# Embedding, selective scan and mixture of experts on one core: TensorE order of the image stage, embedding two segments ahead, step size and product in one tile, shift and product on GpSimd

## The edit

- In the image stage the second image product (`immul` 1) is put behind the first `image2`, and most of the embedding of the first text segment moves ahead of the norm of the image segment. The norm and the transposes of segment 1 move from beside segment 0 to ahead of the scan.
- The text of segments 3 and 4 is embedded one segment earlier than before (`embed_next`, at places 14 or 16 to 30), and the items beside segments 2 to 4 move to other places; the eight "down" items beside segments 3 and 4 are spread over places 0 to 8 instead of 0 to 4.
- `zed` and `dxs` become the two halves of `steps_in`, so that one transfer repeats both; `Bt` and `Ct` become the two halves of `bc`. 64 transfers into `dlt` and `dxr` become 32 into `repeated`, and 40 into `Bt` and `Ct` become 20 into `bc`, of the same bytes in all. A transfer of a half now starts when both the step size and the product are there.
- The shift of a norm is computed by GpSimd, behind the power, from a negated mean that VectorE writes with the statistics. The product `dx` of segments 1 to 4 is computed by GpSimd.

The diff, cut to its core:

```diff
-BEFORE = [("image", 1), ("gather", 4), ("image", 6), ("embed", 2), ("image", 4), ("norm1", 2), ("xtrans", 2),
-          ("embed", 2), ("zproj", 2), ("bcproj", 1), ("softplus", 6), ("embed", 4), ("delta", 4)]
-
-AHEAD = {"embed": (0, 5), "norm1": (5, 7), "xtrans": (7, 8), "zproj": (8, 10), "bcproj": (10, 11),
-         "softplus": (9, 12), "delta": (12, 14), "gather": (12, 28)}
-BEHIND = {"ytrans": (6, 8), "norm2": (9, 11), "second": (11, 14), "hidden": (14, 31)}
+BEFORE = [("image", 1), ("gather", 4), ("image", 5), ("embed", 2), ("image", 2), ("embed", 1), ("image", 3),
+          ("embed", 4), ("norm1", 2), ("xtrans", 2), ("zproj", 2), ("bcproj", 1), ("embed", 1), ("softplus", 6),
+          ("delta", 4), ("next_norm1", 2), ("next_xtrans", 4)]
+
+AHEAD = {"norm1": (3, 5), "xtrans": (6, 7), "zproj": (7, 9), "bcproj": (9, 10), "softplus": (8, 11), "delta": (11, 13)}
+BEHIND = {"ytrans": (6, 8), "norm2": (8, 10), "second": (10, 13)}
+LATER = {"gather": (8, 13), "embed_next": (14, 30)}
 PLANS = [
-    {"norm1": (0, 2), "xtrans": (2, 3), "zproj": (3, 5), "bcproj": (5, 6), "softplus": (4, 7), "delta": (7, 9),
-     "gather": (9, 16)},
-    {**AHEAD, **BEHIND},
-    {"down": (0, 4), **AHEAD, **BEHIND},
-    {"down": (0, 4), **AHEAD, **BEHIND},
-    {"down": (0, 4), **BEHIND},
+    {"zproj": (1, 3), "bcproj": (3, 4), "softplus": (2, 5), "delta": (5, 7), "gather": (8, 16)},
+    {"embed": (0, 5), "norm1": (5, 7), "xtrans": (7, 8), "zproj": (8, 10), "bcproj": (10, 11), "softplus": (9, 12),
+     "delta": (12, 14), "ytrans": (6, 8), "norm2": (9, 11), "second": (11, 14), "hidden": (14, 31),
+     "gather": (9, 14), "embed_next": (16, 30)},
+    {"down": (0, 4), **AHEAD, **BEHIND, **LATER, "hidden": (13, 31)},
+    {"down": (0, 8), **AHEAD, **BEHIND, "hidden": (13, 31)},
+    {"down": (0, 8), **BEHIND, "hidden": (13, 31)},
 ]
...
-        return [("imstats",), ("imnorm", 0), ("imnorm", 1), ("imtrans", 0), ("imtrans", 1), ("immul", 0), ("immul", 1),
-                ("image2", 0), ("place", 0), ("image2", 1), ("place", 1)]
+        return [("imstats",), ("imnorm", 0), ("imnorm", 1), ("imtrans", 0), ("imtrans", 1), ("immul", 0),
+                ("image2", 0), ("immul", 1), ("place", 0), ("image2", 1), ("place", 1)]
...
-            if s:
-                out["embed"] = embed(s)
+        if s == 0:
+            del out["norm1"], out["xtrans"]
+        if s == 1:
+            out["embed"] = embed(1)
         if s + 1 < B:
             out["gather"] = gather(s + 1)
+            if s:
+                out["embed_next"] = embed(s + 1)
         return out
 
...
-    before = take(BEFORE, {"gather": gather(0), "image": image(), "embed": embed(0), **prepare(0)})
+    before = take(BEFORE, {"gather": gather(0), "image": image(), "embed": embed(0), **prepare(0),
+                           "next_norm1": prepare(1)["norm1"], "next_xtrans": prepare(1)["xtrans"]})
...
-        zed = sb("zed", [P, DH, TXT], where=scan_mem)
-        dxs = sb("dxs", [P, DH, TXT], where=scan_mem)
+        steps_in = sb("steps_in", [P, DH, 2 * TXT], where=scan_mem)
         aux = sb("aux", [P, DH, TXT], where=scan_mem)
-        dlt = sb("dlt", [P, DH, NJ, TXT], where=scan_mem)
-        dxr = sb("dxr", [P, DH, NJ, TXT], where=scan_mem)
-        Bt = sb("Bt", [P, NQ, TXT], where=scan_mem)
-        Ct = sb("Ct", [P, NQ, TXT], where=scan_mem)
+        repeated = sb("repeated", [P, DH, NJ, 2 * TXT], where=scan_mem)
+        bc = sb("bc", [P, NQ, 2 * TXT], where=scan_mem)
...
-                    src = bc_rows[s, k].rearrange("(n q) t -> q n t", q=NQ)[q, :, 0:w]
-                    eng.dma_start(tile[:, q, 0:w],
-                                 src.unsqueeze(0).to_broadcast([32, NS4, w])).then_inc(bc_in[q], 16)
+                src = bc_rows[s, 0:2 * N * w].rearrange("(n q c) -> q n c", q=NQ, c=2 * w)[q]
+                eng.dma_start(bc[:, q, 0:2 * w],
+                              src.unsqueeze(0).to_broadcast([32, NS4, 2 * w])).then_inc(bc_in[q], 16)
...
                 w = WIDTH[s]
+                sp.wait_ge(delta_ready, s * DH + h + 1)
+                sp.wait_ge(dx_ready, s * DH + h + 1)
+                if s:
+                    n = last_step(s - 1, h)
+                    sp.wait_ge(decay_ready, n + 1)
+                    sp.wait_ge(bx_ready, n + 1)
                 for j in range(NJ):
-                    for src, ready, tile, arrived in ((zed, delta_ready, dlt, dlt_in), (dxs, dx_ready, dxr, dx_in)):
-                        if j == 0:
-                            sp.wait_ge(ready, s * DH + h + 1)
-                            if s:
-                                n = last_step(s - 1, h)
-                                sp.wait_ge(decay_ready if tile is dlt else bx_ready, n + 1)
-                        sp.dma_start(tile[:, h, j, 0:w],
-                                     src[32 * j:32 * j + 32, h, 0:w].unsqueeze(1).to_broadcast([32, NS4, w])
-                                     ).then_inc(arrived[h][j], 16)
+                    sp.dma_start(repeated[:, h, j, 0:2 * w],
+                                 steps_in[32 * j:32 * j + 32, h, 0:2 * w].unsqueeze(1).to_broadcast([32, NS4, 2 * w])
+                                 ).then_inc(steps_arrived[h][j], 16)
...
+                    if x[0] in ("stats1", "stats2"):
+                        pool.wait_ge(rstd_ready, norms[x])
+                        nc.gpsimd.tensor_tensor(shift_by[0:n, 0:cols], neg_mean[0:n, 0:cols], rstd[0:n, 0:cols],
+                                                ALU.mult).then_inc(shift_ready, 1)
+                elif x[0] == "dx" and x[1]:
+                    s, h = x[1:]
+                    pool.wait_ge(delta_ready, s * DH + h + 1)
+                    all_taken(pool, "xtrans", s)
+                    for j in range(NJ):
+                        pool.wait_ge(steps_arrived[h][j], 16 * s)
+                    nc.gpsimd.tensor_tensor(dxs(s, h), zed(s, h), xT[:, s % 2, h, 0:WIDTH[s]],
+                                            ALU.mult).then_inc(dx_ready, 1)
                 elif x[0] == "gather":
...
-            def stats(s):
+            def stats(x):
+                s = x[1]
                 n = rows_of(s)
+                k = normed_by[("norm" + x[0][-1], s)]
+                if k > 1:
+                    dve.wait_ge(shift_ready, k - 1)
                 ts = tiles_of(s)
                 for k, t in enumerate(ts):
                     last = v.bn_stats(stat[0:n, k, :], h_all[0:n, t, :])
@@ -1180,16 +1207,8 @@
                 for k in range(len(ts)):
                     last = v.bn_aggr(mv[0:n, k, :], stat[0:n, k, :])
                 link(last)
+                v.tensor_scalar(neg_mean[0:n, 0:len(ts)], mv[0:n, 0:len(ts), 0], -1.0, None, ALU.mult)
                 deviation(mv[0:n, 0:len(ts), 1], n, len(ts))
-
-            def shifts(x):
-                s = x[1]
-                n, cols = rows_of(s), len(tiles_of(s))
-                dve.wait_ge(rstd_ready, norms[("stats" + x[0][-1], s)])
-                if normed_by[x] > 1:
-                    dve.wait_ge(normed, normed_by[x] - 1)
-                v.scalar_tensor_tensor(shift_by[0:n, 0:cols], mv[0:n, 0:cols, 0], -1.0, rstd[0:n, 0:cols],
-                                       ALU.mult, ALU.mult).then_inc(shift_ready, 1)
 
...
-                    stats(s)
-                elif kind in ("norm1", "norm2"):
-                    shifts(x)
+                    stats(x)
                 elif kind == "delta":
                     s, h = x[1:]
                     w = WIDTH[s]
                     dve.wait_ge(log_ready, s * DH + h + 1)
-                    v.scalar_tensor_tensor(zed[:, h, 0:w], zed[:, h, 0:w], 0.0, aux[:, h, 0:w], ALU.max, ALU.add
+                    v.scalar_tensor_tensor(zed(s, h), zed(s, h), 0.0, aux[:, h, 0:w], ALU.max, ALU.add
                                            ).then_inc(delta_ready, 1)
-                elif kind == "dx":
+                elif kind == "dx" and x[1] == 0:
                     s, h = x[1:]
-                    w = WIDTH[s]
                     dve.wait_ge(delta_ready, s * DH + h + 1)
                     all_taken(dve, "xtrans", s)
-                    if s:
-                        for j in range(NJ):
-                            dve.wait_ge(dx_in[h][j], 16 * s)
-                    v.tensor_tensor(dxs[:, h, 0:w], zed[:, h, 0:w], xT[:, s % 2, h, 0:w], ALU.mult).then_inc(dx_ready, 1)
+                    v.tensor_tensor(dxs(s, h), zed(s, h), xT[:, s % 2, h, 0:WIDTH[s]], ALU.mult).then_inc(dx_ready, 1)
```

More of the change, by code:

```diff
@@ L252, in embed_scan_moe @@
         shift_by = sb("shift_by", [P, KT])
+        neg_mean = sb("neg_mean", [P, KT])
         shared_mem = ExitStack()
@@ L334, in embed_scan_moe @@
         sorted_x = nc.dram_tensor("sorted_x", (RT * P, DR), FP32).ap()
-        bc_rows = nc.dram_tensor("bc_rows", (SEGS, 2, N, TXT), FP32).ap()
+        bc_rows = nc.dram_tensor("bc_rows", (SEGS, 2 * N * TXT), FP32).ap()
         psum = ctx.enter_context(nc.psum_tensor("psum", [P, 8, 512], FP32))
```

(46 more changed lines are left out.)

## The program it belongs to

```python
def layernorm(x, eps=1e-5):
    return (x - mean(x, -1)) / sqrt(var(x, -1) + eps)

h = concatenate([image_tokens(x), text_embedding(x_txt)], axis=1)   # 4 x (37 + 512) x 256, float32

def selective_scan(x):                                  # N = 16 states for each of D = 256 channels
    A = -exp(A_log)
    B_in, C_in = x @ W_B.T, x @ W_C.T
    delta = softplus(x @ W_delta.T + b_delta)
    for t in range(549):                                # along the tokens of one batch row
        state = exp(delta[:, t, :, None] * A) * state + (delta[:, t] * x[:, t])[:, :, None] * B_in[:, t, None, :]
        y[:, t] = einsum('bdn,bn->bd', state, C_in[:, t]) + D_param * x[:, t]
    return y

h = h + selective_scan(layernorm(h))
h = h + shared_experts_and_top2_of_8(layernorm(h))      # SwiGLU, hidden size 512
```

## Where the time went without the edit

| | before |
|---|---|
| median of 3 runs | 801.97 us (801.75 to 802.33) |
| the profiled execution: time | 801.47 us |
| the profiled execution: span on the core | 799.7 us |
| granted TensorE clock, mean | 0.863 of full speed |
| busy: PE, DVE, ACT, POOL | 596.8, 458.3, 254.1, 342.3 us |
| chain that ended last: PE, DVE, issue | 49%, 17%, 16% of the span |
| PE busy of 36.0 us (50 to 86), clock | 14.11 us, 0.59 |
| DVE busy of 36.0 us (50 to 86, scan of segment 0) | 23.40 us |
| DVE busy of 88.0 us (86 to 174, segment 1) | 82.28 us |
| DVE busy of 94.0 us (174 to 268, segment 2) | 84.85 us |
| DVE busy of 98.0 us (268 to 366, segment 3) | 82.98 us |
| DVE busy of 104.0 us (366 to 470, segment 4 and the end of the scan) | 88.01 us |
| PE busy of 300.0 us (500 to 800, routed experts) | 267.65 us |

### Its profile

The page is one execution under the profiler, slowest core; times in us unless marked ns, Lnnn a source line. Parts: engine busy times, 40 slices in busy tenths (PEclk is TensorE's granted clock), DMA queues, the critical chain, the costliest instruction groups (busy, mean ns, idle before and its releaser), DMA issues.

```text
span 799.7 us, 8404 instructions
## 1 busy us (share of the span) xinstructions
PE 596.8 (75%) x2190; PEld 335.1 (42%) x2190; DVE 458.3 (57%) x680; ACT 254.1 (32%) x521; POOL 342.3 (43%) x337
## 2 busy tenths in 40 slices
PE   3633656366697766987469559983999999999993
PEld 2421423144232642326123145461556666665652
DVE  4247789998999878899959945510222222222220
ACT  0336474244642336433233311101222222222220
POOL 3015765564655534445444520773132333323232
PEclk9766786668799897999659879995999999999997
DMA  5034799124052330513400009932123232322321
GB/s 138 1 93 89 204 309 270 44 67 118 6 108 57 92 75 3 106 52 92 119 1 1 0 0 340 391 108 92 34 41 53 40 50 44 46 48 40 53 41 22
DMA packets 52655, 69.74 MB, mean 87 GB/s; under 512 B 7205, under 2 KB 34086, under 8 KB 52224
## 3 DMA queue, kind: packets, MB, share of 16 engines
q1 hardware_dynamic: 41630, 57.85, 26.2%
q0 software_dynamic: 8624, 10.36, 7.6%
q10 hardware_dynamic: 2354, 0.96, 0.5%
HBM read 35.35 MB, written 17.85 MB: 67 GB/s over the span
## 4 chain that ended last, share of the span: by engine, by line
PE 49%; DVE 17%; issue 16%; POOL 6%; ACT 6%; DMA 2%; DVEq 1%; ACTq 1%; SPq 1%; POOLq 0%
PE psum L862 17%; PE psum L881 8%; PE psum L833 7%; DVE ring L1157 5%; POOL sorted_x L656 4%; DVE ring L1145 4%; PE psum L763 3%; PE psum L871 2%; DVE gated L1293 2%; DVE tanh_h L1286 2%; PE psum L801 2%; PE psum L698 2%; PE psum L823 2%; PE psum L852 1%; PE psum L753 1%
## 5 line engine op out<-in xcount | busy, mean ns | idle before, releaser
L615 POOL TENSOR_TENSOR ring<-ring,Ct 128x512 f32<-128x512 f32 (+1 forms) x144 | 195.2, 1359 | 170.6 <-DVE ring L1157 155.1
L1157 DVE TENSOR_TENSOR_SCAN ring<-psum,after_image,ring 128x512 f32<-128x512 f32 x128 | 163.0, 1274 | 6.1 <-ACT psum L940 5.6
L940 ACT ACTIVATE psum<-dlt,a_neg 128x512 f32<-128x512 f32 (+1 forms) x160 | 99.3, 627 | 155.2 <-DVE ring L1157 155.0
L597 POOL DMA_INDIRECT out<-ry,aim x39 | 61.2, 1570 | 164.0 <-ACT ry L1080 156.3
L1145 DVE TENSOR_TENSOR ring<-dxr,Bt 128x512 f32<-128x512 f32 x128 | 109.0, 851 | 12.4 <-DVE gated L1293 7.4
L698 PE MATMUL psum<-ring,red 128*32 128x512 f32 (+1 forms) x320 | 50.0, 673 | 76.7 <-POOL ring L615 76.7
L1373 DVE TENSOR_TENSOR rgate<-rsilu,psum 128x512 f32<-128x512 f32 x39 | 26.8, 688 | 129.4 <-PE psum L862 129.4
L823 PE MATMUL psum<-x2T,w1s 128*128 128x512 f32 (+1 forms) x160 | 76.9, 609 | 5.1 <-DVE tanh_h L1286 5.1
L862 PE MATMUL psum<-w1r,xgT 128*128 x156 | 75.6, 608 | 1.8 <-issue 1.5
L881 PE MATMUL psum<-w2r,rgT 128*128 x312 | 73.9, 380 | 1.5 <-DVE rgT L1377 1.5
L862 PE MATMUL psum<-w3r,xgT 128*128 x156 | 74.6, 601 | 0.0
(11 more groups left out here) (155 smaller groups left out, 696.9 us busy)
## 6 DMA issues: line engine op xcount, KB each, us to landing
dlt<-zed SPq DMA_DIRECT2D x32, 256.0 KB, 5.1
dxr<-dxs SPq DMA_DIRECT2D x32, 256.0 KB, 5.4
sorted_x<-x_all SPq DMA_DIRECT2D x1, 5418.0 KB, 27.4
xg<-sorted_x SPq DMA_DIRECT2D x40, 129.0 KB, 2.5
Bt<-bc_rows SPq DMA_DIRECT2D x16, 256.0 KB, 3.8
Ct<-bc_rows SPq DMA_DIRECT2D x16, 256.0 KB, 4.6
w1r<-in_w SPq DMA_DIRECT2D x8, 512.0 KB, 7.7
w3r<-in_w SPq DMA_DIRECT2D x8, 512.0 KB, 10.3
```

What stands on the lines that cost most here:

```text
L597: pool.indirect_dma_start(a["out"], bass.IndirectOffsetOnAxis(ap=aim[:, j:j + 1], axis=0), ry[:, j % 2, :], None, bounds_check=TOKENS + SP ...
L615: nc.gpsimd.tensor_tensor(r, r, c, ALU.mult).then_inc(hc_ready, 1)
L940: ins = nc.scalar.activation(out, src, ACT.Exp, scale=a_neg[:, h, j, q:q + 1])
L1157: v.tensor_tensor_scan(r, decay[i % 2][:, 0:len(js) * WIDTH[s]], r, start, ALU.mult, ALU.add).then_inc(state_ready, 1)
```

## Timing with the edit

The edit saved 3.3% of the run time.

| | before | after |
|---|---|---|
| median | 802.15 us (801.75 to 805.6, 4 runs) | 775.96 us (775.45 to 777.38, 4 runs) |
| the profiled execution: time, span | 801.47, 799.7 us | 775.97, 774.2 us |
| ratio after to before | | 0.9667 (0.9638 to 0.9697) |
| busy: PE, DVE, ACT, POOL | 596.8, 458.3, 254.1, 342.3 us | 589.7, 445.2, 254.4, 356.7 us |
| first scan of the first step starts at | 52.05 us | 49.20 us |

The span is 25.5 us shorter: 2.85 us ahead of the first scan, 17.9 us in the scan (411.3 to 393.4 us), and 4.3 us between the end of the scan and the first scattered row (36.2 to 31.9 us). Behind that the two kernels differ by 0.5 us.

A forecast was written before the change was run, and what follows sets the result against it. VectorE was taken to bound the kernel from the scan's first step to its end, TensorE the routed experts behind. Savings of 30 us less 9 given back made 21 us off 802.15 us: 781 us, range 769 to 793.

The forecast's parts named there:

- Shift off VectorE: Beside text steps: VectorE loses a shift of about 1.0 us for a small negation; with seven norms some 6 us saved.
- Product off VectorE: In the scan: VectorE loses eight products of 0.69 us or more, some 6 us saved.
- Waits for "down": VectorE's 15.3 us of waits in eight: spread over eight steps instead of four, 8 us saved.
- Waits for the decay in segment 0: Most of 13.6 us stands there; with segment 1's norm and transposes ahead of the scan, 5 us saved.
- Transfers ahead of segment 1: Idle 4.25 us before segment 1: step sizes made earlier and half as many issues should save 3 us.
- Start: Before the first step: embedding products ahead of the image norm's transposes put some 5 us on the chain.
- copy: Ahead of the first decay: an embedding copy that held it up, after 2.81 us of waiting, goes; 2 us saved.
- GpSimd slowing VectorE's products: GpSimd's extra operations lengthen VectorE's products, 0.66 us alone and 2.19 us at worst; 4 us given back.
- The strongest way to the other side: GpSimd delays VectorE's products, "down" waits move to transposes: gains vanish, later start remains, about 806 us; slower given 0.05.

## Afterwards

### Why the prediction was right, and where its reasons were wrong

The forecast was 781 us, within 769 to 793; measured were 775.96 us, a ratio of 0.9667 (0.9638 to 0.9697) to the kernel before. The direction and the size hold, while most of the terms of the sum were put on the wrong part of the change. That the sum of 21 us came near the measured 26 is in good part luck: of the 12 us counted for shift and product on GpSimd the runs show 3 to 4 beside the scan, and the largest gains, at the start, in segment 3 and behind the scan, were counted under other causes or not at all.

**The main cause is the new order of the work.** With all places as before, and shift, product and joined tiles as in the change, the kernel took 795.99 us, a ratio of 0.9895: 18 of the 26 us are gone; of the 8 us left, 4.3 are the shift's, behind the scan. The opposite run, the new order alone on the kernel before, was not made. VectorE was busy for the same time in the scan (344.2 against 343.9 us), but idle for 65.6 us instead of 49.5. The gain is idle time that VectorE no longer spends at three places:

- The start and segment 0. With these alone as before, the kernel took 783.93 us (0.9766), 8 us more. Norm and transposes of segment 1 were brought ahead of the scan, so step sizes and products of that segment, their transfers and those of B and C come earlier; the idle time ahead of segment 1 was 4.1 us instead of 9.3. Most of this is no gain on the kernel before, where that idle time was 4.25 us: with the old places, joined tiles and GpSimd's products had made it longer.
- Segment 3, 94.3 us against 100.3 us with the old places. In the kernel before, TensorE did four "down" items there with the embedding of the next text segment between them, and VectorE waited for three of them, up to 3.7 us each; with the embedding a segment earlier the segment took 94.3 us whether "down" was spread or not. The kernel before took 100.0 us there. Of the 6.0 us against the old places, 1.8 are TensorE's clock (below).
- Segments 1, 2 and 4, together 4.7 us shorter than with the old places (85.7, 93.2 and 85.2 us against 86.9, 95.2 and 86.6). In segment 4 the new places need the spreading: with "down" within four places it took 89.8 us.

That the embedding, and not another of the items that moved with it, gives the gain of segment 3 is read from the traces and was not tried alone.

**A term that the forecast left out: TensorE's clock.** The first products of the shared experts in a segment, which VectorE's first tanh waits for, took 1.98 us at a granted clock of 1.00 (2.4 GHz), and 3.4 to 3.8 us where it was near 0.50 (1.2 GHz); the router's products ahead of them took 1.88 or 3.57 us. Which of the two came changed with the order of the work: in segment 2 they took 3.57 and 3.4 us in the changed kernel and in two more with the same order there, and 1.88 and 1.98 us with the product back on VectorE. In both, TensorE had been idle for 5.9 us a little earlier, so what decides it stays open. It moves single segments by 1.5 to 3.4 us, both ways.

**Shift off VectorE: forecast 6 us beside the scan.** There it gave next to nothing: with the shift back, VectorE was busy for 7.0 us more in the scan, and the scan took 393.7 us, against 393.4 (segment 2 was 1.2 us shorter for TensorE's clock, the others together 1.4 us longer). It gave 4.3 us at a place that the forecast left out, behind the scan, where the shift of the last norm stood on VectorE behind two "down" items, 6.7 us after the variance was there; on GpSimd it came 1.4 us after it. The kernel with the shift back took 781.67 us (0.9704).

**Product off VectorE: forecast 6 us.** Measured in all nothing: with the product back the kernel took 777.35 us (0.9647). VectorE had 8.2 us more to do in the scan, and the scan was 0.9 us longer. The nothing is in part chance, as TensorE's clock made segment 2 shorter by 3.4 us and segment 4 longer by 1.7; in the other three segments the product on VectorE cost 2.6 us, where VectorE had 5.9 us more to do. The failed step in both terms is that an item's busy time was counted as a gain because its engine is busy for most of the stretch. VectorE's line also meets waits for other engines, for the decay and for the first tanh of a segment, and there it only waits longer when it comes earlier. This is plainest with the old places and joined tiles, in segment 2, where TensorE's products took the same time: shift and product on GpSimd took 5.0 us of work off VectorE (86.9 to 81.9 us), its wait for the first tanh grew from 0.6 to 4.5 us, and the segment was 0.8 us shorter. In the whole scan they took 12.5 us off VectorE (356.7 to 344.2 us) and gave it 8.9 us more of idle time (56.6 to 65.6 us). Of the 3.5 us that the scan was shorter, 3.4 stand in segment 4, where VectorE had the same work: the norm came 1 us earlier there, and the first products of the shared experts took 1.98 us instead of 3.78.

**Waits for "down": forecast 8 us.** Of the 15.3 us that it started from, 4.5 stand behind the scan. Within the scan they fell by 10.0 us, from 10.8 to 0.8 us, but the forecast gave the reason as the spreading: with "down" within four places again and all else as in the change they were 5.9 us, and the kernel took 781.42 us (0.9743). In segment 3, the largest part, they fell from 7.6 to 1.6 us without the spreading; there it was, by the traces, the embedding that had moved.

**Waits for the decay in segment 0: forecast 5 us.** They did not fall (8.0 to 8.2 us in segment 0, 13.6 to 14.8 in the whole scan). Norm and transposes had left ScalarE's line there, but it still waited for TensorE's projections of segment 1, 2.74 us for the first, and the decays stood behind that wait. **Transfers ahead of segment 1: forecast 3 us.** The idle time stayed, 4.25 to 4.11 us. Two effects cancel: a transfer into the joined tile starts only when both halves are there, and with the old places the idle time was 5.3 us with the joined tiles alone and 8.4 and 9.3 us with shift and product on GpSimd too; the earlier step sizes win it back. The Trainium skill, Perfetto Trace Analysis, section DMA Optimizations, names both sides, larger transfers for less overhead and smaller ones because some can start sooner. The trace shows both, and they nearly balance. The 80 transfers of step sizes and products (64 of them in the text segments) became 40, and 256 KB that landed in 5.1 and 5.4 us became 512 KB in 8.9 us with the joined tiles alone; on the other side ScalarE, which issues B and C of segment 0 ahead of the first decay, needed 2.8 us for four issues where eight had taken 5.4. The joined tiles alone gave a ratio of 0.9971 (0.9946 to 0.9996).

**Start: 5 us given back, less 2 us for a copy.** Instead the first scan started 2.85 us earlier. The embedding ahead of the image norm's transposes did delay them, from 31.34 to 33.32 us, as ScalarE had its copies to make ahead of the norm; in part it fell into time in which TensorE waited for that norm (3.97 us idle before, 1.54 us after). But the same products no longer stand between these transposes and the projections for the step sizes, which started at 34.40 us instead of 35.15. The copy left the place ahead of the first decay, as forecast, and the first decay came 1.0 us earlier. The rest the forecast did not name: the statistics of segment 1, 2.0 us of VectorE at 49.7 us between the first product and the first scan, now stand at 40.4 us, while the transfers run.

**GpSimd slowing VectorE's products: 4 us given back.** The ring's products of the text segments took 109.4 us, before 109.0, and the eight step sizes 8.9 us, before 7.2; but with the product back on VectorE they still took 109.3 and 8.6 us, so GpSimd's product accounts for 0.4 us. With the old places shift and product on GpSimd made it 2.9 us (108.4 to 112.8 and 7.2 to 5.7 us). One product of 0.66 us grew to 3.43 us while GpSimd ran two multiplications of 1.27 us. The Trainium skill, SBUF — State Buffer, section SBUF: two separate sides, describes an exclusive lock on a port pair that the two engines share, which a VectorE operation with two inputs in SBUF needs as well; this case's trace agrees, with that 3.43 us, which ended 0.56 us behind the second multiplication. Some of it had been there before: the product that left had taken VectorE 1.05 us on average, and 0.69 us at best.

**The strongest way to the other side**, that relief would vanish into waits, is what happened to most of the work moved beside the scan. What it missed is that the order took away waits of its own.

### What to carry to other kernels

On an in-order engine, moving work off it pays only up to the next wait for another engine, as the rows of VectorE show here. Before counting an item's busy time as a gain, follow the line to that wait and ask what ends it: here, in a segment where the items that it waited for stayed in their places, 5.0 us off VectorE were worth 0.8 us. Before calling the difference of two kernels the worth of an item, compare the times of TensorE's products too: here its granted clock hid a cost of some 2 us. Look also at the stretch behind the loop, where a tiny operation behind two that wait can hold up a whole chain (4.3 us here); and where two transfers are joined, ask which half arrives last.

### What had not been expected of the hardware

The shift, on 128 x 4 values, took VectorE 0.15 us behind the scan and, in the kernel before, 1.00 to 1.06 us in all six places beside the text steps, where GpSimd multiplies for the scan. With the shift back on VectorE it took 1.01 and 1.26 us in segment 3, but one in segment 2 took 0.14. GpSimd does the same multiplication in 0.20 us. The product of 128 x 512 took GpSimd 1.51 us on average, against 1.05 us on VectorE before.
